# Graph attention with two layer norms on one core: no fill of the gathered tiles, another order of the first loads, and the last norm by halves on VectorE

## The chip, the cores and the metric

The kernel runs on one core of a Trainium2 chip. Its time is device microseconds of one launch of the whole program; lower is better. An execution that was profiled has a span too, from its first to its last instruction.

## The reference, cut

Eight graphs of 1500 nodes with 64 features, and a dense 0/1 adjacency with about two ones in a row (density 0.00133):

```python
# x (8, 1500, 64), adj (8, 1500, 1500), 4 heads of 16 outputs
def gat(h, a, kernel, attention_kernel, attention_kernel_2, bias):
    feats   = einsum('bnf,hfo->bhno', h, kernel)
    f_self  = einsum('bnf,hfd->hbnd', h, attention_kernel)
    f_other = einsum('bnf,hfd->hbdn', h, attention_kernel_2)
    masked  = a[None] * einsum('hbnd,hbdm->hbnm', f_self, f_other)
    masked  = where(masked >= 0, masked, 0.2 * masked) / sqrt(16) + where(a == 0, -1e9, 0)
    attn    = softmax(masked) * (a != 0)
    return relu(einsum('bhnm,bhmo->bhno', attn, feats) + bias)   # as (b, n, h*o)
x = layernorm(x + gat(x, adj, ...))
x = layernorm(x + (adj / clip(adj.sum(2), 1)) @ x)
```

## The kernel before, in words

A graph ("batch") is 12 tiles of 128 nodes, the last of 92. The kernel does no dense attention: from the adjacency it finds the few neighbours of each row and gathers their projected rows. Five instruction streams are written out by hand, one for each engine, and joined by semaphores; there is no planner, so the order in the code is the order on each engine.

For each batch: `load_x` brings x to `x_in`; `project` (TensorE) transposes it (L606) and multiplies it by `w_all`, the weights with the bias as 65th row (L617), ScalarE copies the result to `proj`, and `write_table` stores it to a table in DRAM. `load_adj` brings 12 tiles of adjacency through four places of `adj_in`; tile t waits until tile t-4 is transposed. `extract` transposes each tile (L629), ScalarE copies it as fp8 to `adjT` (L888), and TensorE multiplies by `key_mat` (L648), whose entries number the columns; VectorE takes the largest of these numbers as keys (`take_keys`, L1080). GpSimd gathers table rows by them (L525) into `gathered`. VectorE makes scores and weighted sums, TensorE returns the lists' sums to their rows, VectorE does the first norm. `aggregate` (L819) multiplies `adjT` by x1, split in three bf16 parts, in six groups of two tiles; VectorE adds the parts (L1390), ScalarE divides by the degree (L994). `finish`, `last_deviation`, `last_normalise` and `last_scale` are the second norm. For every batch but the last it is done beside the next batch's work; the last one's stands alone at the end.

Batch b+1's extraction runs beside batch b's attention. `dense` takes rows that fit no list; it runs under a branch and with these inputs no row takes it.

**The start.** VectorE fills PSUM (`ring`, `mid`, `misc`; `psum_cleared` after L1017), row F of `w_all` and of `xT` (L1018, L1019) and constants. GpSimd makes masks and numberings (`const_ready`, 16 in all, the last by L517), then fills `sq` (L518), both tiles `gathered` (L519, L520; 128 x 5248 f32 each) and `quarter_adj` (L521). After `const_ready` VectorE copies the identity to `spread` (L1045) and `ident_bf` (L1047), adds to `quarter_iota` (L1048), and builds `key_mat` (L1051 to L1062). The SP queue issues: three weights (L405), the bias after `pad_ready` 5 (which needs L1018), `w_self_pad` and `w_other_pad` (L410; only the dense branch reads them), batch 0's x, four tiles of adjacency, batch 1's x, two table rows, a zero store to `dense_x1_dram`, `write_table(batch0)`. TensorE begins so:

```python
pe.wait_ge(weights_in, 16 * 5); pe.wait_ge(bias_in, 16)
pe.wait_ge(const_ready, 16);    pe.wait_ge(psum_cleared, 1)
pe.wait_ge(spread_ready, 1)
pe.matmul(misc[:, 0:P], spread..., spread...)      # L596, then ScalarE copies it to same_row
pe.wait_ge(same_row_ready, 1)
pe.wait_ge(key_mat_ready, 1)
...
project(batch0)
extract(batch0, range(T))
```

**The end.** After the last group of `aggregate` VectorE subtracts (L1398) and takes the mean (L1400, L1402) over all 12 tiles; ScalarE squares and sums tile by tile (L913, 12 times two instructions), takes the root (L917); VectorE inverts (L1408) and makes the bias (L1409); ScalarE scales tile by tile (L923, 12 times); SP stores (L396).

Of the kernel before, what the change touches and what calls it, by code (L numbers as in the profile page):

```python
# [14 lines left out]
P = 128  # L15
# [19 lines left out]
def gat_resnorm_kernel(nc, x, adj, w_feat, w_self, w_other, bias, out):  # L35
# [35 lines left out]
    with ctx:  # L71
# [180 lines left out]

        weights_in, bias_in, const_ready, pad_ready, mask_ready, cleared, psum_cleared = (
# [37 lines left out]
        var_ready, std_ready = sem("var_ready"), sem("std_ready")  # L291
        mean_ready, last_squared, last_std_ready, last_step, scale_ready = (
# [109 lines left out]
        def _(sp):  # L402
# [6 lines left out]
            for dst, w in ((w_self_pad, w_self), (w_other_pad, w_other)):  # L409
                sp.dma_start(dst[:, :].rearrange("f (h o) -> f h o", h=HEADS)[:, :, 0:ATT],  # L410
                             w.rearrange("h f o -> f h o")).then_inc(weights_in, 16)
# [48 lines left out]
            load_x(batch1)  # L460
            sp.wait_ge(bias_in, 16)
            for p in range(2):
                sp.dma_start(table[p][0:1, :], w_all[F:F + 1, OTHER:SELF]).then_inc(dram_init, 16)
            sp.wait_ge(cleared, 4)
# [13 lines left out]
        def _(pool):  # L478
# [40 lines left out]
            pool.memset(gathered[0][:, :, :], 0.0).then_inc(cleared, 1)  # L519
            pool.memset(gathered[1][:, :, :], 0.0).then_inc(cleared, 1)  # L520
# [59 lines left out]
            pool.wait_ge(cleared, 4)  # L580
# [9 lines left out]
        def _(pe):  # L590
            pe.wait_ge(weights_in, 16 * 5)
# [3 lines left out]
            pe.wait_ge(spread_ready, 1)  # L595
            pe.matmul(misc[:, 0:P], spread[:, :, :].rearrange("k q r -> k (q r)"),  # L596
                      spread[:, :, :].rearrange("k q r -> k (q r)"), start=True, stop=True
                      ).then_inc(same_row_ps_ready, 1)
            pe.wait_ge(same_row_ready, 1)
            pe.wait_ge(key_mat_ready, 1)  # L600
# [255 lines left out]
            project(batch0)  # L856
            extract(batch0, range(T))
            rank_rows(batch0)
# [7 lines left out]
        def _(act):  # L866
# [43 lines left out]
            def last_deviation(b):  # L910
                act.wait_ge(mean_ready, b.j + 1)
                for t in range(T):
                    last = act.activation(sq[:, t, :], centred[:, t, :], ACT.Square, bias=last_stat[:, 0, t:t + 1],  # L913
                                          accum_out=last_stat[:, 1, t:t + 1])
                last.then_inc(last_squared, 1)
                act.wait_ge(last_squared, b.j + 1)
                act.activation(last_stat[:, 2, :], last_stat[:, 1, :], ACT.Sqrt, bias=eps[:, :], scale=1.0 / F  # L917
                               ).then_inc(last_std_ready, 1)

# [49 lines left out]
            def period(b, next_b, after_next):  # L969
                if next_b:  # L970
                    copy_adjT(next_b, range(EARLY, EARLY + 3))
                exponentials(b)
                if next_b:
                    copy_adjT(next_b, range(EARLY + 3, T))
                if b.j:
                    last_deviation(batches[b.j - 1])
                factors(b)
                if b.j:
                    last_normalise(batches[b.j - 1])
                if next_b:  # L980
                    copy_forward(next_b)
                if after_next:
                    copy_xT(after_next)
                    copy_proj(after_next, range(0, 3))
                root(b)
                if after_next:
                    copy_proj(after_next, range(3, T // 2))
                dense(b)
                for g in range(KG):
                    if after_next:  # L990
                        copy_adjT(after_next, (g,))
                    for t in (2 * g, 2 * g + 1):
                        act.wait_ge(agg_read, AGG0 + KG * b.j + g + 1)
                        act.activation(messages[:, t, :], messages[:, t, :], ACT.Identity,  # L994
                                       scale=inv_degree[:, t:t + 1]).then_inc(message_ready, 1)

            act.wait_ge(same_row_ps_ready, 1)
            act.copy(same_row[:, :], misc[:, 0:P]).then_inc(same_row_ready, 1)
# [3 lines left out]
            copy_proj(batch0, range(T // 2))  # L1002
            copy_adjT(batch0, range(T))
# [5 lines left out]
            last_deviation(batches[-1])  # L1009
            last_normalise(batches[-1])  # L1010
# [3 lines left out]
        def _(dve):  # L1014
            dve.memset(ring_flat[:, :, :], 0.0)
            dve.memset(mid[:, :, :], 0.0)
            dve.memset(misc[:, :], 0.0).then_inc(psum_cleared, 1)  # L1017
            dve.memset(w_all[F:F + 1, :], 0.0).then_inc(pad_ready, 1)  # L1018
            dve.memset(xT[F:F + 1, :], 1.0)  # L1019
            for p in range(2):  # L1020
                dve.memset(bases[p][:, 1:2], float(N * (p - 2)))
                for q in range(4):
                    dve.memset(bases[p][QROWS * q:QROWS * (q + 1), 0:1], float(4 * N * (p - 2) + q - 4))
# [380 lines left out]

            def last_scale(b):
# [130 lines left out]
            def period(b, next_b, after_next):  # L1536
# [38 lines left out]
                if after_next:  # L1575
                    take_keys(after_next, (0,))
                aggregate(b, range(3, 5))
# [6 lines left out]
                assert agg.count == STEPS_AGG, agg.count  # L1584
# [13 lines left out]
            last_scale(batches[-1])  # L1598
# [22 lines left out]
```

## Time and profile before

| | |
|---|---|
| time, median of 3 runs | 640.67 us (638.64 to 641.21) |
| the profiled execution's own time | 640.45 us |
| its span | 638.7 us |
| mean granted TensorE clock | 0.79 |
| busy share: PE, DVE, ACT, POOL | 67%, 66%, 49%, 62% |
| DMA | 112.16 MB, mean 176 GB/s |

No engine is busy throughout. The span has a start (0 to 32 us: fills, first loads, first projection), batch 0's extraction and gathers (32 to about 110 us), periods of about 70 us, and a tail after the last gather. Where the time goes is read from the chain of waits, the work that ended last followed back to its releaser, and from the timelines of the start and of the tail. PE is TensorE, PEld its weight load, DVE VectorE, ACT ScalarE, POOL GpSimd, SPq the queue from which SyncE issues transfers. "issue" is time in which an engine waited for nothing that the profile shows.

### The profile page before, as it was taken

How to read it: one execution, taken by the hardware profiler on the slowest of the kernel's cores; microseconds unless marked ns; L12 is line 12 of the kernel's file. 1: busy time of each engine (PE TensorE's matmuls, PEld its weight loads, DVE VectorE, ACT ScalarE, POOL GpSimd, SP SyncE). 2: the span in 40 equal slices, each digit the busy share in tenths (PEclk: the TensorE clock that was granted, in tenths of full speed). 3: DMA queues.
4: the chain of work that ended last, by engine and by line, in shares of the span. 5: the costliest groups of instructions: out<-in, count | busy, mean ns of one | idle time of the engine just before them, and what ended most of it. 6: DMA issues, size and time to landing. Idle time of an engine off the chain costs nothing.

```text
span 638.7 us, 13650 instructions
## 1 busy us (share of the span) xinstructions
PE 426.4 (67%) x5170; PEld 401.8 (63%) x5170; DVE 423.4 (66%) x1131; ACT 312.8 (49%) x631; POOL 395.9 (62%) x367
## 2 busy tenths in 40 slices
PE   0685663678964897679767996499658975371190
PEld 0674653668954797569756896489547975271190
DVE  8322631995599468966697569936995589867721
ACT  0264252314585366744673568436753577134315
POOL 8037677767775767857775767577767777570000
PEclk9998786766987598668976798659975997695686
DMA  5399289566968497848965796759693983221101
GB/s 158 112 318 328 85 253 235 135 217 153 263 179 267 101 237 225 264 87 232 274 208 145 187 283 169 223 132 241 201 285 93 222 247 68 68 47 28 27 2 25
DMA packets 75654, 112.16 MB, mean 176 GB/s; under 512 B 45796, under 2 KB 57798, under 8 KB 75558
## 3 DMA queue, kind: packets, MB, share of 16 engines
q1 hardware_dynamic: 64550, 87.85, 42.2%
q0 software_dynamic: 11008, 23.05, 20.1%
q8 instruction: 57, 0.93, 0.6%
q14 instruction: 39, 0.32, 0.2%
HBM read 101.26 MB, written 9.61 MB: 174 GB/s over the span
## 4 chain that ended last, share of the span: by engine, by line
PE 38%; DVE 31%; DMA 8%; issue 7%; ACT 6%; SPq 5%; POOL 3%; POOLq 1%; ACTq 0%; DVEq 0%
PE mid L819 15%; PE mid L617 8%; PE ring L629 5%; PE mid L648 5%; SPq L396 4%; ACT work L923 4%; DVE prod L1215 4%; POOL gathered L525 3%; DMA x_in<-in_x_dram 3%; PE mid L606 3%; DMA adj_in<-in_adj_dram 3%; DVE keys L1080 3%; DMA gathered<-table,quarter_index 3%; DVE prod L1205 2%; DVE score L1211 2%
## 5 line engine op out<-in xcount | busy, mean ns | idle before, releaser
L525 POOL DMA_INDIRECT gathered<-table,index x192 | 222.8, 1160 | 96.1 <-DVE index L1069 49.1
L888 ACT CAST adjT<-ring 128x1536 fp8e4<-128x1536 bf16 x96 | 133.9, 1406 | 87.9 <-PE ring L629 53.5
L819 PE MATMUL mid<-x_parts,adjT 128*128 128x192 bf16 (+3 forms) x1152 | 117.5, 264 | 24.4 <-DVE x_parts L1382 24.4
L819 PEld LDWEIGHTS mid<-x_parts,adjT 128*128 128x128 fp8e4 (+3 forms) x1152 | 108.8, 106 | 26.8 <-DVE x_parts L1382 24.6
L525 POOL DMA_INDIRECT gathered<-table,list_index x96 | 103.2, 1075 | 29.2 <-issue 28.6
L629 PE MATMUL ring<-ident_bf,adj_in 128*128 128x128 bf16 (+3 forms) x1152 | 88.6, 235 | 31.8 <-DMA adj_in<-in_adj_dram 22.4
L629 PEld LDWEIGHTS ring<-ident_bf,adj_in 128*128 128x128 bf16 (+3 forms) x1152 | 79.4, 110 | 38.8 <-DMA adj_in<-in_adj_dram 25.6
L648 PE MATMUL mid<-key_mat,adjT 128*128 128x128 f16 (+1 forms) x1248 | 92.5, 230 | 12.4 <-ACT adjT L888 11.7
L648 PEld LDWEIGHTS mid<-key_mat,adjT 128*128 128x128 fp8e4 (+1 forms) x1248 | 80.9, 104 | 15.8 <-issue 9.2
L1080 DVE MAX8 keys<-mid 128x8 f32<-128x252 f32 x96 | 36.0, 416 | 53.3 <-PE mid L648 53.3
L1390 DVE TENSOR_REDUCE prod<-mid 128x128 f32<-128x384 f32 x48 | 26.7, 556 | 62.9 <-PE mid L819 62.9
L617 PE MATMUL mid<-w_all,xT 65*128 65x192 f32 x192 | 59.8, 505 | 0.0
L994 ACT ACTIVATE prod<-prod,inv_degree 128x64 f32<-128x64 f32 x96 | 28.2, 340 | 62.8 <-DVE prod L1390 62.8
L617 PEld LDWEIGHTS mid<-w_all,xT 65*128 65x128 f32 x192 | 56.2, 314 | 0.7
L525 POOL DMA_INDIRECT gathered<-table,quarter_index x40 | 46.6, 1164 | 15.7 <-issue 11.0
L682 PE MATMUL ring<-states,onehot_g 128*128 128x72 bf16 x288 | 25.6, 219 | 21.8 <-DVE states L1294 21.8
L879 ACT COPY proj<-mid 128x384 f32<-128x384 f32 x48 | 22.8, 476 | 26.1 <-PE mid L617 26.0
L606 PE MATMUL mid<-ident,x_in 128*64 128x128 f32 x96 | 20.4, 397 | 21.9 <-DMA x_in<-in_x_dram 18.5
L1205 DVE TENSOR_TENSOR prod<-gathered,proj 128x1536 f32<-128x1536 f32 (+3 forms) x32 | 25.4, 834 | 14.5 <-DMA gathered<-table,quarter_index 14.5
L682 PEld LDWEIGHTS ring<-states,onehot_g 128*128 128x128 bf16 x288 | 19.1, 112 | 23.0 <-issue 23.0
L913 ACT ACTIVATE work<-work,last_stat 128x64 f32<-128x64 f32 x96 | 31.9, 335 | 2.2 <-DVE last_stat L1402 2.2
L923 ACT ACTIVATE work<-work,last_stat 128x64 f32<-128x64 f32 x96 | 32.6, 424 | 0.5 <-DVE last_stat L1409 0.5
(202 smaller groups left out, 716.0 us busy)
## 6 DMA issues: line engine op xcount, KB each, us to landing
adj_in<-in_adj_dram SPq DMA_DIRECT2D x88, 750.0 KB
table<-proj SPq DMA_DIRECT2D x8, 704.0 KB
adj_in<-in_adj_dram SPq DMA_DIRECT2D x8, 468.8 KB
gathered<-table,index POOLq DMA_INDIRECT x192
x_in<-in_x_dram SPq DMA_DIRECT2D x8, 352.0 KB
gathered<-in_x_dram SPq DMA_DIRECT2D x8, 352.0 KB
out_dram<-work SPq DMA_DIRECT2D x8, 352.0 KB
gathered<-table,list_index POOLq DMA_INDIRECT x96
```

Of the source, the lines that this page charges most:

```text
L525: pool.indirect_dma_start(dst, None, src, bass.IndirectOffsetOnAxis(ap=index, axis=0), bounds_check=last, oob_is_err=False).then_inc(semap ...
L606: last = pe.transpose(mid[0:F, t // 4, P * (t % 4):P * (t % 4) + ROWS[t]], x_in[b.p][0:ROWS[t], t, :], ident[0:ROWS[t], 0:ROWS[t]])
L617: last = pe.matmul(mid[0:ROWS[t], g % 3, 256 * (t % 2):256 * (t % 2) + C], xT[:, P * t:P * t + ROWS[t]], w_all[:, :], start=True, stop=True)
L629: last = pe.transpose(ring[0:ROWS[c], t % 2, c, 0:ROWS[t]], adj_high[0:ROWS[t], s, P * c:P * c + ROWS[c]], ident_bf[0:ROWS[t], 0:ROWS[t]])
L648: last = pe.matmul(mid[:, KEY_BANK[g], at:at + P], adjT[b.p][0:ROWS[c], c, P * t:P * t + P], key_mat[0:ROWS[c], i, :], start=(i == 0 or CH ...
L682: pe.matmul(returned[:, half, t - t0, :], onehot_g[:, t, :], states_upper[:, k, t // 3, :], start=(k == 0), stop=False)
L819: last = pe.matmul(mid[0:ROWS[t], g % 2, 256 * (t % 2):256 * (t % 2) + 3 * F], adjT[b.p][0:ROWS[c], c, P * t:P * t + ROWS[t]], x1_upper[0: ...
L888: act.copy(adjT[b.p][:, :, P * t:P * t + ROWS[t]], ring[:, t % 2, :, 0:ROWS[t]], saturate=False).then_inc(adjT_ready, 1)
L913: last = act.activation(sq[:, t, :], centred[:, t, :], ACT.Square, bias=last_stat[:, 0, t:t + 1], accum_out=last_stat[:, 1, t:t + 1])
L923: last = act.activation(y[:, t, :], centred[:, t, :], ACT.Identity, scale=last_stat[:, 3, t:t + 1], bias=last_stat[:, 4, t:t + 1])
L1080: dve.max(keys[:, t, :], bank[:, t % 2, :, 0:CLASSES])
L1205: return dve.tensor_tensor(prod[:, a0 * F:a1 * F].rearrange("p (t s f) -> p t s f", s=slots, f=F), gathered[b.p][:, a0:a1, OTHER:FEAT].rea ...
```

## The change

GpSimd no longer fills the two `gathered` tiles. VectorE's first five fills come in another order. The pads `w_self_pad` and `w_other_pad` are loaded after batch 1's x and counted by a semaphore of their own, which TensorE awaits before `extract(batch0)`. TensorE runs `project(batch0)` before the product of `spread` and before it waits for `key_mat`; ScalarE's copies follow that order. In the last period alone, the second norm is done for tiles 0 to 5 and 6 to 11 in turn, on VectorE, which squares, sums and scales; ScalarE takes only the two roots. The first half's moments stand between groups 3 and 4 of `aggregate`.

```diff
@@ sync @@
             sp.wait_ge(pad_ready, 5)
             sp.dma_start(w_all[F:F + 1, FEAT:SELF], bias...).then_inc(bias_in, 16)
-            for dst, w in ((w_self_pad, w_self), (w_other_pad, w_other)):
-                sp.dma_start(dst..., w.rearrange("h f o -> f h o")).then_inc(weights_in, 16)
...
             load_x(batch0)
             load_adj(batch0, range(4))
             load_x(batch1)
+            for dst, w in ((w_self_pad, w_self), (w_other_pad, w_other)):
+                sp.dma_start(dst..., w.rearrange("h f o -> f h o")).then_inc(pads_in, 16)
             sp.wait_ge(bias_in, 16)
...
-            sp.wait_ge(cleared, 4)
+            sp.wait_ge(cleared, 2)
@@ gpsimd @@
             pool.memset(sq, 0.0).then_inc(cleared, 1)
-            pool.memset(gathered[0][:, :, :], 0.0).then_inc(cleared, 1)
-            pool.memset(gathered[1][:, :, :], 0.0).then_inc(cleared, 1)
             pool.memset(quarter_adj[:, :], 0.0).then_inc(cleared, 1)
...
-            pool.wait_ge(cleared, 4)
+            pool.wait_ge(cleared, 2)
@@ tensor @@
-            pe.wait_ge(weights_in, 16 * 5)
+            pe.wait_ge(weights_in, 16 * 3)
             pe.wait_ge(bias_in, 16)
             pe.wait_ge(const_ready, 16)
             pe.wait_ge(psum_cleared, 1)
-            pe.wait_ge(spread_ready, 1)
-            pe.matmul(misc[:, 0:P], spread..., spread...).then_inc(same_row_ps_ready, 1)
-            pe.wait_ge(same_row_ready, 1)
-            pe.wait_ge(key_mat_ready, 1)
...
             project(batch0)
+            pe.wait_ge(spread_ready, 1)
+            pe.matmul(misc[:, 0:P], spread..., spread...).then_inc(same_row_ps_ready, 1)
+            pe.wait_ge(key_mat_ready, 1)
+            pe.wait_ge(pads_in, 32)
             extract(batch0, range(T))
+            pe.wait_ge(same_row_ready, 1)
             rank_rows(batch0)
@@ scalar @@
+            def last_root(n):
+                t0, t1 = HALVES[n]
+                act.wait_ge(half_var_ready, n + 1)
+                act.activation(last_stat[:, 2, t0:t1], last_stat[:, 1, t0:t1], ACT.Sqrt, bias=eps[:, :], scale=1.0 / F
+                               ).then_inc(half_std_ready, 1)
...
                 for g in range(KG):
                     if after_next:
                         copy_adjT(after_next, (g,))
+                    if not next_b and g == 5:
+                        last_root(0)
...
-            act.wait_ge(same_row_ps_ready, 1)
-            act.copy(same_row[:, :], misc[:, 0:P]).then_inc(same_row_ready, 1)
             act.wait_ge(const_ready, 16)
             copy_xT(batch0)
             copy_proj(batch0, range(T // 2))
+            act.wait_ge(same_row_ps_ready, 1)
+            act.copy(same_row[:, :], misc[:, 0:P]).then_inc(same_row_ready, 1)
             copy_adjT(batch0, range(T))
...
             pipeline(period)
-            last_deviation(batches[-1])
-            last_normalise(batches[-1])
+            last_root(1)
@@ vector @@
-            dve.memset(ring_flat[:, :, :], 0.0)
-            dve.memset(mid[:, :, :], 0.0)
-            dve.memset(misc[:, :], 0.0).then_inc(psum_cleared, 1)
             dve.memset(w_all[F:F + 1, :], 0.0).then_inc(pad_ready, 1)
             dve.memset(xT[F:F + 1, :], 1.0)
+            dve.memset(mid[:, :, :], 0.0)
+            dve.memset(ring_flat[:, :, :], 0.0)
+            dve.memset(misc[:, :], 0.0).then_inc(psum_cleared, 1)
...
+            def half_moments(b, s, n):
+                t0, t1 = HALVES[n]
+                v, wide = centred[:, t0:t1], [P, t1 - t0, F]
+                dve.wait_ge(message_ready, T * b.j + t1)
+                dve.wait_ge(y_stored, Y0 + 48 * b.j)
+                s.after(s(dve.tensor_tensor(v, x1[:, t0:t1, :], messages[:, t0:t1], ALU.subtract)))
+                s.after(s(dve.tensor_reduce(last_stat[:, 0, t0:t1], v, X, ALU.add)))
+                s.after(s(dve.tensor_scalar(last_stat[:, 0, t0:t1], last_stat[:, 0, t0:t1], 1.0 / F, None, ALU.mult)))
+                s.after(s(dve.tensor_tensor(v, v, last_stat[:, 0, t0:t1].unsqueeze(2).broadcast_to(wide), ALU.subtract)))
+                s.after(s(dve.tensor_tensor(u[:, t0:t1], v, v, ALU.mult)))
+                dve.tensor_reduce(last_stat[:, 1, t0:t1], u[:, t0:t1], X, ALU.add).then_inc(half_var_ready, 1)
+            def half_scale(s, n):
+                t0, t1 = HALVES[n]
+                v, wide = centred[:, t0:t1], [P, t1 - t0, F]
+                dve.wait_ge(half_std_ready, n + 1)
+                s.after(s(dve.reciprocal(last_stat[:, 3, t0:t1], last_stat[:, 2, t0:t1])))
+                return dve.tensor_tensor(v, v, last_stat[:, 3, t0:t1].unsqueeze(2).broadcast_to(wide), ALU.mult)
...
+                if not next_b:
+                    halves = Steps(dve, half_step, 0)
+                    aggregate(b, (3,))
+                    half_moments(b, halves, 0)
+                    aggregate(b, (4, 5))
+                    half_scale(halves, 0)
+                    half_moments(b, halves, 1)
+                    half_scale(halves, 1).then_inc(y_ready, 1)
+                    return
                 aggregate(b, range(3, 5))
...
             pipeline(period)
-            last_scale(batches[-1])
```

## Rows read from the trace of the kernel before

**Rows 1.** The page's part 4: shares of the span on the chain, by engine.

```profile
PE 38%; DVE 31%; DMA 8%; issue 7%; ACT 6%; SPq 5%; POOL 3%; POOLq 1%; ACTq 0%; DVEq 0%
```

**Rows 2.** Timeline, 0 to 22 us, DVE and POOL: start us, us, engine, line.

```profile
5.81 1.34 DVE L1019 MEMSET xT<- 1x1536 f32 x1 [0.27 <-issue]
...
6.51 0.85 POOL L517 MEMSET adjT<- 128x432 fp8e4 x2
...
7.99 4.47 POOL L519 MEMSET gathered<- 128x5248 f32 x1
...
11.57 5.73 DVE L1045 COPY spread<-ident 32x128 f32<-32x128 f32 x1
...
16.81 0.41 POOL L521 MEMSET quarter_adj<- 128x375 f32 x1
...
21.22 0.22 DVE L1062 SCALAR_TENSOR_TENSOR key_mat<-in_half,key_mat 128x13 f16<-128x13 f32 x1
```

**Rows 3.** Chain of waits, 17 to 45 us: start us, us, what.

```profile
17.45 0.77 PE misc L596 x2
...
21.60 2.68 PE mid L606 x12
24.28 7.74 PE mid L617 x24
32.02 1.29 PE ring L629 x12
...
37.04 7.25 DMA adj_in<-in_adj_dram
```

**Rows 4.** Timeline, SP's queue (start us, us of issuing), 0 to 62 us.

```profile
2.24 0.61 SPq L405 DMA_DIRECT2D w_all<-in_L_gnn_kernel_dram  x1
...
7.22 1.74 SPq L396 DMA_DIRECT2D x_in<-in_x_dram  x3
...
11.03 6.38 SPq L396 DMA_DIRECT2D x_in<-in_x_dram  x3
...
32.56 2.43 SPq L438 DMA_DIRECT2D table<-proj  x3
35.04 25.49 SPq L428 DMA_DIRECT2D adj_in<-in_adj_dram  x13
```

**Rows 5.** DMA view, 0 to 45 us: the last number is us to landing.

```profile
w_all<-in_L_gnn_kernel_dram SPq DMA_DIRECT2D x1, 16.0 KB, 2.2
```

**Rows 6.** Windows, TensorE: stretch, its us, busy (instructions), granted clock, DMA share, GB/s.

```profile
8.00:10.50 2.50, 0.00 (x0) 1.00 0.88 179
24.07:31.50 7.43, 7.43 (x26) 1.00 0.00 0
75.90:79.80 3.90, 3.90 (x26) 1.00 0.25 70
```

**Rows 7.** Timeline of the tail, 616 to 639 us.

```profile
618.33 0.56 DVE L1390 TENSOR_REDUCE prod<-mid 128x128 f32<-128x384 f32 x1 [1.50 <-PE mid L819]
...
622.45 0.56 DVE L1390 TENSOR_REDUCE prod<-mid 128x128 f32<-128x384 f32 x1 [1.50 <-PE mid L819]
...
629.96 0.30 ACT L917 ACTIVATE last_stat<-last_stat,eps 128x12 f32<-128x12 f32 x1
630.30 0.23 DVE L1408 RECIPROCAL last_stat<-last_stat 128x12 f32<-128x12 f32 x1 [4.49 <-ACT last_stat L917]
...
634.87 2.01 SPq L396 DMA_DIRECT2D out_dram<-work  x3
```

**Rows 8.** Chain of waits, 622 to 631 us: start us, us, what.

```profile
623.04 0.59 ACT prod L994 x2
...
625.85 4.09 ACT work L913 x24
```

**Rows 9.** The view of line 1378 (half-size operations), 604 to 610 us.

```profile
L1378 DVE TENSOR_TENSOR x_parts<-x_parts x2: 549/554/558, 605.8 to 606.3; 128x384 f32<-128x384 f32 x2
```

**Rows 10.** Groups by line, ACT: count | busy us, mean ns | idle before.

```profile
L917 ACT ACT_TABLE_LOAD x7 | 9.0, 1283 | 0.1
```

More of the change, by code:

```diff
@@ L251, in gat_resnorm_kernel @@
         d_list_ps = misc[:, 384:386]
+        pads_in = sem("pads_in")
         weights_in, bias_in, const_ready, pad_ready, mask_ready, cleared, psum_cleared = (
@@ L291, in gat_resnorm_kernel @@
         var_ready, std_ready = sem("var_ready"), sem("std_ready")
+        half_step, half_var_ready, half_std_ready = sem("half_step"), sem("half_var_ready"), sem("half_std_ready")
         mean_ready, last_squared, last_std_ready, last_step, scale_ready = (
@@ L408, in _ @@
             sp.dma_start(w_all[F:F + 1, FEAT:SELF], bias.rearrange("a b h o -> (a b) (h o)")).then_inc(bias_in, 16)
-            for dst, w in ((w_self_pad, w_self), (w_other_pad, w_other)):
-                sp.dma_start(dst[:, :].rearrange("f (h o) -> f h o", h=HEADS)[:, :, 0:ATT],
-                             w.rearrange("h f o -> f h o")).then_inc(weights_in, 16)
             def load_x(b):
@@ L460, in _ @@
             load_x(batch1)
+            for dst, w in ((w_self_pad, w_self), (w_other_pad, w_other)):
+                sp.dma_start(dst[:, :].rearrange("f (h o) -> f h o", h=HEADS)[:, :, 0:ATT],
+                             w.rearrange("h f o -> f h o")).then_inc(pads_in, 16)
             sp.wait_ge(bias_in, 16)
@@ L594, in _ @@
             pe.wait_ge(psum_cleared, 1)
-            pe.wait_ge(spread_ready, 1)
-            pe.matmul(misc[:, 0:P], spread[:, :, :].rearrange("k q r -> k (q r)"),
-                      spread[:, :, :].rearrange("k q r -> k (q r)"), start=True, stop=True
-                      ).then_inc(same_row_ps_ready, 1)
-            pe.wait_ge(same_row_ready, 1)
-            pe.wait_ge(key_mat_ready, 1)
             def project(b):
@@ L856, in _ @@
             project(batch0)
+            pe.wait_ge(spread_ready, 1)
+            pe.matmul(misc[:, 0:P], spread[:, :, :].rearrange("k q r -> k (q r)"),
+                      spread[:, :, :].rearrange("k q r -> k (q r)"), start=True, stop=True
+                      ).then_inc(same_row_ps_ready, 1)
+            pe.wait_ge(key_mat_ready, 1)
+            pe.wait_ge(pads_in, 32)
             extract(batch0, range(T))
+            pe.wait_ge(same_row_ready, 1)
             rank_rows(batch0)
@@ L1583, in period @@
                 finish(b, agg)
-                assert agg.count == STEPS_AGG, agg.count
+                assert agg.count == (STEPS_AGG if next_b else 1), agg.count
             batch0, batch1 = batches[:2]
```

## The prediction

> **What bounds the kernel now.** I read the chain of waits first. PE has 38% of it and VectorE 31% [rows 1]: no engine is the bound, and what counts is what each stretch waits for last. The change touches two stretches, the start and the tail; between them no instruction changes. So I read the start and the tail line by line and ask of the middle only whether it passes a shift on.
>
> The start. VectorE's two copies of the identity, the first of only 32 x 128, last from 11.57 to 17.30, while GpSimd's fills run from 7.99 to 17.22 [rows 2]. They end together: the copies stand still for as long as GpSimd fills. Behind them `key_mat` is ready at 21.44. TensorE does a small product at 17.45 and then nothing until 21.60, 0.16 us after `key_mat`; only then comes the first projection, 2.68 us of transposes and 7.74 us of products, to 32.02, when the first adjacency tile is transposed [rows 3]. The projection needs no `key_mat`. SP's queue waits for it too: the table's write goes out at 32.56, and the fifth adjacency tile follows it at 35.04 [rows 4]. From there the DMA engines carry the stretch (on the chain a transfer of 7.25 us follows a release by TensorE) [rows 3].
>
> The tail. The last aggregate sum is at 622.45 to 623.01, and the output's issue at 634.87 [rows 7]. In between lie only short dependent steps, two of them long: ScalarE's 24 instructions for the squares, 4.09 us [rows 8], and its 12 scalings, which fill most of what is left between the inverse (from 630.30) and the output's issue [rows 7].
>
> **The change, start.** (1) What `project(batch0)` waits for now. VectorE's five fills are the same in another order, so `psum_cleared` comes when the last of them ended before, at 7.15; `const_ready` comes with the end of L517, 7.36 [rows 2]. The third weight's issue ends at 2.85, and it lands 2.2 us after issue at the latest [rows 4, 5]. Row F of `w_all` is now VectorE's first and short fill, so the bias needn't wait for the PSUM fills, and the two pad loads no longer stand ahead of x: x is issued at 2.85 plus one short issue, about 3.25 (before 7.22, so 3.97 earlier). From 8.0 to 10.5 the DMA moved 179 GB/s x 2.5 us = 447 KB [rows 6], which is x's 375 KB, the pads' 32 and the first of the adjacency; so x landed some 3.3 us after its first issue. Its last small part is issued 1.74 us in and needs about 2.2 more. New landing: 6.6 to 7.2. The last condition is thus `const_ready`, and TensorE starts at about 7.5, against 21.60: 14.1 us earlier.
>
> (2) The projection takes 2.68 + 7.74 = 10.42 us as before, to 17.9. Behind it the small product costs 0.77 [rows 3], where it had been before the projection; the copy to `same_row` is hidden beside the first transposes. The first transpose starts at 18.65 instead of 32.02: 13.35 earlier for TensorE, but 14.1 for ScalarE's copies of the projection and so for SP's table write (18.45 instead of 32.56) and the tiles behind it.
>
> (3) The waits that were added ahead of `extract`. `key_mat`: without the fills the two copies need some 0.4 us instead of 5.73 (the larger has 128 elements per partition, and a 384-element operation takes 0.55 [rows 9]), then 17.30 to 21.44 = 4.14 us as before, so 11.57 + 0.4 + 4.14 = 16.1, 2.5 us before it is wanted. Pads: SP is held 6.38 us at batch 1's x by its own backlog [rows 4]; all of this moves 3.97 earlier, to 13.45. Two issues of 0.61 follow and 2.2 to landing: about 17, allowing nothing for a longer queue. Slack 1.6 us; all of `extract` and all engines behind it would wait if it were late. The two table rows, the zero store and the table write are queued behind the pads on SP; they are three short issues, an estimated 1 to 2 us by the 0.61 of a weight, so SP is free by about 16.5, and the table write waits for ScalarE until 18.45 anyway. `cleared` 2 comes at about 8.5. The first gather needs keys, far later.
>
> (4) Does the middle pass it on? Nothing there depends on an absolute time. TensorE's 0.75 us are lost at the first tiles alone: from the fifth tile on it waits for transfers, which are issued 14.1 us earlier. Bounds 13.3 and 14.2; I take 13.9, near the upper end, since the DMA engines, which now start 14.1 earlier, carry the stretch.
>
> **The change, tail** (on the old time axis). The moments of half 0 begin at 618.33 + 0.56 + 0.03 = 618.92; ScalarE's messages for groups 0 to 2 are long done. Each half's moments are five wide operations of 384 elements and one small. The trace shows wide ones at 0.55 each, but two together end 1.03 after the first began, so 0.5 to 0.58 each with the step between them; I take 0.53, and 0.20 for the small one: 2.85, to 621.77. Group 4 is then summed 1.4 us late (ends 622.36). Its bank is not written again, and group 5 of TensorE waits only for group 3's sum; group 5 is summed at 622.45 as before [rows 7], if the moments take under 2.95. ScalarE: group 4's messages 0.59 to 622.98, root of half 0 0.31 to 623.3, group 5's messages to 623.9. VectorE: from 623.32 inverse 0.25, scaling 0.53, to 624.1; moments of half 1 2.85, to 626.95; root 0.33, inverse 0.25, scaling 0.53, to 628.1 (root and inverse as in [rows 7]). Output issued at 628.13 instead of 634.87: 6.7 us earlier. Removed are 24 + 12 ScalarE instructions; seven wide VectorE operations stand in their place, all on the path. Bounds: seven times 0.05 either way, and 0.5 more if group 5 slips: 6.0 to 7.1. The store itself (2.01 us of issuing) stays.
>
> The Trainium skill, "VectorE: DVE Perf Modes", section on the TRN2 errata, says that an operation reading SBUF pays a fixed extra latency, so cutting in halves costs more in all than it saves: here it speaks against the change, since 12 wide operations replace six. With its figure of 58 cycles beside one cycle an element a half operation would be an estimated 0.46 us and the tail gain 7.2; the rows' 0.55 decides.
>
> **Sum.** Against the profiled execution's own 640.45: 640.45 - 13.9 - 6.7 = 619.85. That execution lies 0.2 under the median of the three runs, 640.67; I give 619.8. Own range, from the bounds and the runs' spread of about 1.3 either way: 618.0 to 621.9.
>
> **The rivals.**
> A, setup stays long: the copies' 5.7 us are not the fills' doing. Then `key_mat` stays at 21.44, the first transpose starts at 21.5 instead of 32.02 and the start gives 10.5: 623.2. Against it: both copies end within 0.1 us of the last fill. Chance 0.06.
> B, a faster projection: in the start 26 products took 7.43 us, and from 75.9 on, as many matmuls take 3.90, both under a printed clock of 1.00 [rows 6]. By their durations the first ran at 1.2 GHz and the second at 2.4, so the clock printed for the start is not to be trusted. If TensorE reached 2.4 early, the projection would end some 5 us sooner, but then `key_mat` (16.1) decides: 2.5 more gained, 617.3. Against it: in the old start 10 us of unbroken fp32 work did not raise it. Chance 0.06.
> The Trainium skill, "TensorE: Matmul & The Clock Gate", section "What's actually happening", has it that the low clock is the default and activity releases it, which by itself would make B the rule; the old start's durations speak against that for this fp32 work.
> C, the tail's roots load tables: each root in the periods has a load of 1.28 us ahead [rows 10], seven in all; the eighth, last one has none. If the new order brings one ahead of each root, 2 x 1.28 = 2.6 are lost: 622.4. Chance 0.06.
> D, slower than before: TensorE's clock. PE holds 38% of the chain, 243 us, at a mean of 0.79, that is 192 us of full clock. If the shifted phases of work and idle let the clock fall in the seven periods, the gain is gone where these 192 us take 264, a mean of 0.73; at 0.70 they take 274, and the time is 619.8 + 31 = 651. For it: the clock is a third of the matter and changes many times in a run. Against it: the middle's order and gaps are unchanged, and three runs lie within 2.6 us. Chance 0.03.
>
> **How the numbers follow.** Forecast 0.79, A 0.06, B 0.06, C 0.06, D 0.03. The range takes in A, B and C and the spread: 616.5 to 624.0. About 0.5%, 3.2 us, is what a measurement can tell from no change. Forecast, A, B and C are all faster by over that: 0.96. Between the cases, where much of the start's and the tail's gain is lost, 0.01; slower 0.03.
>
> **What would show it.** In the new profile: `spread`'s copy under 0.4 us; L606's successor starts at 7.4 to 7.7; last projection copy near 18.4; first transpose near 18.7, with `key_mat` done at 16; table write issued at 18.5; the fifth adjacency tile issued near 21 instead of 35.04. In the tail, from the end of the last aggregate sum to the output's issue 5.1 us instead of 11.9, and no table load there. It would be wrong if pads or x land late (TensorE idle before the projection or before the first transpose), if half operations take 0.6 or more, or if the mean granted clock moves by over 0.02.

## The result and the profile after

The changed kernel takes 621.63 us (median of 4 runs, 619.12 to 621.85), the kernel before 639.65 in the same comparison: ratio 0.971, 95% interval 0.967 to 0.975. It is faster, 18.0 us by the medians; 619.8 was predicted, in a range of 616.5 to 624.0. The gain was put at 20.6 (13.9 for the start, 6.7 for the tail). The profiled executions' spans differ by more, 638.7 to 617.4, that is 21.3 us; why, is a point of its own below.

The head of the page, and the chain by engine (as [rows 1]):

```profile
span 617.4 us, 13626 instructions
...
PE 38%; DVE 29%; DMA 11%; issue 6%; ACT 5%; SPq 5%; POOL 3%; POOLq 1%; ACTq 0%; DVEq 0%
```

The timeline of the start (start us, us, engine, line), which answers to [rows 2 to 4]:

```profile
2.90 0.50 SPq L410 DMA_DIRECT2D w_all<-in_L_gnn_bias_dram  x1
...
3.44 1.55 SPq L398 DMA_DIRECT2D x_in<-in_x_dram  x3
...
7.03 6.72 SPq L398 DMA_DIRECT2D x_in<-in_x_dram  x3
...
7.58 2.68 PE L600 MATMUL mid<-ident,x_in 128*64 128x128 f32 x12 [7.58 <-POOL adjT L519]
...
8.69 1.28 ACT L873 ACT_TABLE_LOAD   x1 [8.69 <-PE mid L600]
...
10.71 8.02 PE L611 MATMUL mid<-w_all,xT 65*128 65x192 f32 x24 [0.46 <-ACT xT L873]
...
11.52 0.21 DVE L1054 COPY spread<-ident 32x128 f32<-32x128 f32 x1
...
14.44 0.62 SPq L461 DMA_DIRECT2D w_other_pad<-nn_attention_kernel_dram  x1
...
15.72 0.22 DVE L1071 SCALAR_TENSOR_TENSOR key_mat<-in_half,key_mat 128x13 f16<-128x13 f32 x1
...
19.27 2.43 SPq L437 DMA_DIRECT2D table<-proj  x3
...
19.38 2.74 PE L623 MATMUL ring<-ident_bf,adj_in 128*128 128x128 bf16 x24
```

The queue issues x at 3.44, and TensorE starts at 7.58, released by the last fill behind `const_ready`. `spread`'s copy takes 0.21 us instead of 5.73, and `key_mat` is ready at 15.94. The table write goes out at 19.27 instead of 32.56, 13.3 us earlier. One thing was not foreseen: ScalarE's table load at 8.69. It stands behind ScalarE's first waits now, between the first transposes and its first copy, so that TensorE stands idle for 0.46 us before the products start at 10.71.

The DMA view of the start (last number: us to landing), the second pad:

```profile
w_other_pad<-nn_attention_kernel_dram SPq DMA_DIRECT2D x1, 16.0 KB, 3.8
```

Issued at 14.44, it lands at 18.2, 1.2 us before TensorE wants it; the working had it land at about 17.

The timeline of the tail, which answers to [rows 7, 8]:

```profile
604.10 0.55 DVE L1420 TENSOR_TENSOR work<-x_parts,prod 128x384 f32<-128x384 f32 x1
...
606.67 0.55 DVE L1425 TENSOR_REDUCE last_stat<-work 128x6 f32<-128x384 f32 x1
607.14 1.17 DVE L1399 TENSOR_REDUCE prod<-mid 128x128 f32<-128x384 f32 x2
...
608.21 0.28 ACT L925 ACTIVATE last_stat<-last_stat,eps 128x6 f32<-128x6 f32 x1
608.40 0.57 ACT L1004 ACTIVATE prod<-prod,inv_degree 128x64 f32<-128x64 f32 x2
608.53 0.19 DVE L1431 RECIPROCAL last_stat<-last_stat 128x6 f32<-128x6 f32 x1 [0.22 <-ACT last_stat L925]
...
609.23 0.55 DVE L1420 TENSOR_TENSOR work<-x_parts,prod 128x384 f32<-128x384 f32 x1
...
611.79 0.55 DVE L1425 TENSOR_REDUCE last_stat<-work 128x6 f32<-128x384 f32 x1
612.38 0.30 ACT L925 ACTIVATE last_stat<-last_stat,eps 128x6 f32<-128x6 f32 x1 [3.41 <-DVE last_stat L1425]
...
613.53 2.01 SPq L398 DMA_DIRECT2D out_dram<-work  x3
```

From the end of the last sum (607.14 + 1.17 = 608.31) to the store's issue at 613.53 it is 5.22 us; in the kernel before 623.01 to 634.87, 11.86. The gain is 6.64. Half 0's moments take 604.10 to 607.22, 3.12 us. Group 4's sum comes late, and group 5's follows at once, but that one ends no later than it would have without the moments ahead of it.

### The profile page after: what moved, and what is told of

It is laid out like the page before. It is cut to its first block, busy times and chain, and to the rows that moved or that the text cites. A ratio compares the mean times of both kernels' runs of the same rounds, so it can differ in the third digit from the quotient of the medians.

```text
span 617.4 us, 13626 instructions
## 1 busy us (share of the span) xinstructions
PE 422.8 (68%) x5170; PEld 397.8 (64%) x5170; DVE 423.0 (69%) x1142; ACT 304.3 (49%) x596; POOL 384.8 (62%) x365
## 4 chain that ended last, share of the span: by engine, by line
PE 38%; DVE 29%; DMA 11%; issue 6%; ACT 5%; SPq 5%; POOL 3%; POOLq 1%; ACTq 0%; DVEq 0%
PE mid L813 15%; PE mid L611 8%; PE ring L623 6%; PE mid L642 5%; SPq L398 4%; DMA adj_in<-in_adj_dram 4%; DMA x_in<-in_x_dram 3%; DVE prod L1224 3%; ACT work L931 3%; POOL gathered L525 3%; DMA gathered<-table,quarter_index 3%; DVE keys L1089 3%; PE mid L600 3%; DVE prod L1214 2%; DVE score L1220 2%
## 5 line engine op out<-in xcount | busy, mean ns | idle before, releaser
L813 PEld LDWEIGHTS mid<-x_parts,adjT 128*128 128x128 fp8e4 (+3 forms) x1152 | 107.5, 105 | 27.2 <-DVE x_parts L1391 24.7
L1089 DVE MAX8 keys<-mid 128x8 f32<-128x252 f32 x96 | 36.0, 416 | 45.5 <-PE mid L642 44.8
L611 PE MATMUL mid<-w_all,xT 65*128 65x192 f32 x192 | 56.4, 482 | 0.5 <-ACT xT L873 0.5
L611 PEld LDWEIGHTS mid<-w_all,xT 65*128 65x128 f32 x192 | 52.9, 297 | 1.5 <-ACT xT L873 0.8
L525 POOL DMA_INDIRECT gathered<-table,quarter_index x40 | 44.1, 1102 | 15.2 <-issue 11.3
L600 PE MATMUL mid<-ident,x_in 128*64 128x128 f32 x96 | 19.2, 379 | 26.3 <-DMA x_in<-in_x_dram 18.8
L600 PEld LDWEIGHTS mid<-ident,x_in 128*64 128x64 f32 x96 | 14.1, 155 | 29.5 <-DMA x_in<-in_x_dram 19.7
L525 POOL DMA_INDIRECT quarter_adj<-in_adj_dram,quarter_load x8 | 8.0, 997 | 34.7 <-DVE quarter_load L1170 34.7
```

Of the source, the lines that this page charges most:

```text
L525: pool.indirect_dma_start(dst, None, src, bass.IndirectOffsetOnAxis(ap=index, axis=0), bounds_check=last, oob_is_err=False).then_inc(semap ...
L600: last = pe.transpose(mid[0:F, t // 4, P * (t % 4):P * (t % 4) + ROWS[t]], x_in[b.p][0:ROWS[t], t, :], ident[0:ROWS[t], 0:ROWS[t]])
L611: last = pe.matmul(mid[0:ROWS[t], g % 3, 256 * (t % 2):256 * (t % 2) + C], xT[:, P * t:P * t + ROWS[t]], w_all[:, :], start=True, stop=True)
L813: last = pe.matmul(mid[0:ROWS[t], g % 2, 256 * (t % 2):256 * (t % 2) + 3 * F], adjT[b.p][0:ROWS[c], c, P * t:P * t + ROWS[t]], x1_upper[0: ...
L1089: dve.max(keys[:, t, :], bank[:, t % 2, :, 0:CLASSES])
```

## The experiments

A projection's "products" are the 24 matmuls of `x` by `w_all`, once per batch. The first ones are ahead of the table write. They come at two speeds, which answer to the two levels of TensorE's clock, 1.2 and 2.4 GHz (the windows further down have both). Counted from the end of the transposes, as in [rows 3], they take 7.7 us at the low level, and 4.5 to 4.6 where they run mostly at the high one; counted from their own start, as in the timelines, 7.9 to 8.0 and 4.7 to 4.8. Batch 0's projection is the first, batch 1's the second. Some edits below are shown shortened. Gains in us beside a ratio are worked out from the ratio, unless the medians are named.

**The whole change again**, and then each part alone. First the whole, unedited.

> The whole change again, to size its gain better and to see whether the middle passes the start's shift on. Theory (the shift passes whole): 13.3 us earlier at the first table write, 13 to 15 at every later landmark, 6.7 in the tail, so 20 us less than before. Rival (the middle swallows a part: TensorE's clock or the DMA engines fall back): the first table write is again 13.3 earlier, but the last period's first root comes only 11 or less earlier, and the whole gains 18 or less.

620.99 us against 638.08 (ratio 0.973, interval 0.968 to 0.978), 17.2 us less, from 14.0 to 20.2. The table write is again at 19.27; ScalarE's root of the first norm in the last period comes at 593.05, 11.2 us ahead of 604.28 in the kernel before, though in the profile above it was 590.41, 13.9 ahead. So up to that root the middle took 2 us of the shift in this profile, and in the other none.

**The start alone.** The tail's part undone:

```diff
-                if not next_b: ... (the last norm by halves)
-            last_root(1)
+            last_deviation(batches[-1])
+            last_normalise(batches[-1])
```

> The start's part alone; the last norm as before. Theory: 13.3 us less than before, and the tail from the last sum to the store's issue takes 11.9 us. Rival (the start's shift is diluted in the middle): 10 us or less.

626.76 us, ratio 0.985 (0.980 to 0.990): 9.7 us less, from 6.6 to 12.8; by the medians 11.3. The table write is at 19.28 and the last sum to the store's issue takes 11.86 us, as expected; the last root comes 15.2 ahead in the profile. So the times speak for the rival's 10 (the interval leaves 13.3 out by 0.5), and the profile, which is of the fastest of the six runs, for 13.3. This stays open.

**The tail alone**, on the kernel before:

```diff
+                if not next_b: ... (the last norm by halves)
-            last_deviation(batches[-1])
-            last_normalise(batches[-1])
+            last_root(1)
```

> The last norm by halves on VectorE alone; the start as before. Theory: 6.6 us less than before, with 5.2 us from the last sum to the store's issue. If the two parts together give less than the sum of the parts alone, they share a cost; theory says the gains add.

630.56 us, ratio 0.991 (0.987 to 0.995): 5.9 us less, 3.4 to 8.3; by the medians 7.5. From the last sum to the issue it is 5.21 us. The parts alone give 9.7 + 5.9 = 15.6 and by the medians 18.8, the whole 17.2 and 17.1 in the same comparison: they add, within what can be told. This profile has something else in it: the start, which was not touched, ended 3.2 us sooner than in the kernel before (table write 29.34 instead of 32.56), since its first products took 4.5 us and not 7.7. By batch 1's table write, at 80.79, nothing of that was left: the three profiles of the kernel before have it at 79.6 to 81.1.

**Only the fills taken away:**

```diff
-            pool.memset(gathered[0][:, :, :], 0.0).then_inc(cleared, 1)
-            pool.memset(gathered[1][:, :, :], 0.0).then_inc(cleared, 1)
```

> Only the two fills of the gathered tiles are taken away; order of loads, fills and projection as before. Theory (GpSimd's fills hold VectorE's copies of the identity): the first copy takes 0.2 us instead of 5.7, the key matrix is done near 16.0 instead of 21.4, the projection starts 5.4 us earlier and the whole gains 5 us. Rival (the copies are slow for a reason of their own): copy still 5.7 us, no gain.

632.98 us, ratio 0.993 (0.990 to 0.997): 4.4 us less, 2.2 to 6.6; 5.1 by the medians. Its timeline of the start:

```profile
11.57 0.21 DVE L1043 COPY spread<-ident 32x128 f32<-32x128 f32 x1
...
15.78 0.22 DVE L1060 SCALAR_TENSOR_TENSOR key_mat<-in_half,key_mat 128x13 f16<-128x13 f32 x1
...
18.63 4.68 PE L615 MATMUL mid<-w_all,xT 65*128 65x192 f32 x24
...
23.84 2.43 SPq L438 DMA_DIRECT2D table<-proj  x3
```

The copy takes 0.21 us and `key_mat` is ready 5.4 us sooner, at 16.00. So it was GpSimd's fills that held VectorE. The table write is 8.7 us earlier; the other 3.3 us come again from products of 4.5.

**The fills put back** into the changed kernel:

```diff
+            pool.memset(gathered[0][:, :, :], 0.0).then_inc(cleared, 1)
+            pool.memset(gathered[1][:, :, :], 0.0).then_inc(cleared, 1)
```

> The changed kernel with the two fills of the gathered tiles put back. Theory: the key matrix is again done at 21.3 instead of 15.9, but now only the first transposes wait for it, not the projection: 2 us later at the first transpose (21.5 instead of 19.4), the table write unchanged at 19.3, so 1 to 2 us more in all. Rival (the fills are the larger part of the gain, as before the change): 5 us more.

621.78 us, ratio 0.973 (0.969 to 0.977), against 0.973 for the whole change: no loss that can be measured. The rival's 5 us are out; the 1 to 2 us of the theory are too little for these intervals. The timeline:

```profile
11.52 1.03 DVE L1056 COPY spread<-ident 32x128 f32<-32x128 f32 x1
...
12.86 4.50 DVE L1062 TENSOR_SCALAR in_half<-node 128x6 f32<-128x6 f32 x1
...
19.29 2.43 SPq L437 DMA_DIRECT2D table<-proj  x3
...
21.00 0.22 DVE L1073 SCALAR_TENSOR_TENSOR key_mat<-in_half,key_mat 128x13 f16<-128x13 f32 x1
...
21.33 2.74 PE L625 MATMUL ring<-ident_bf,adj_in 128*128 128x128 bf16 x24 [1.87 <-DVEq L1075]
```

`key_mat` is at 21.22 again, and the first transpose waits for it, 1.95 us longer than without the fills. It isn't `spread`'s copy that is held here: it gets done between the two fills (1.03 us), and the second fill holds an operation of six elements per partition, `in_half`, for 4.50. The third profile of the kernel before, which is unedited, shows the same (copy 0.98, `in_half` 4.50), the other two 5.73 and 0.15. What is held changes from run to run, and `key_mat` is ready at 21.2 to 21.4 either way. The table write stays at 19.29, and the 2 us are made up on the way: the last adjacency tile of batch 0 is transposed from 45.8 on, against 44.8 to 45.9 in the four profiles with the new start, the late table load and no fills. So the fills are worth 5 us where the projection stands behind `key_mat` and nothing that the times can tell where it doesn't.

**The last norm on VectorE, over all 12 tiles at once**, behind the last sum:

```diff
-                t0, t1 = HALVES[n]
+                t0, t1 = 0, T
```

> The changed kernel, but the last norm on VectorE over all 12 tiles at once, behind the last aggregate sum. Theory: five wide operations of 0.98, one small 0.2, root 0.33, inverse 0.25, scaling 0.97 and the messages' 0.6 are 7.3 us from the last sum to the store's issue, against 5.2 by halves and 11.9 on ScalarE: so the change of engine gives 4.6 of the tail's 6.7 us and the halves 2.1. Rival (halving costs as much as it saves): 5.5 or less.

622.31 us, ratio 0.975 (0.971 to 0.979), not to be told from the change by its time. The timeline tells it:

```profile
611.01 0.56 DVE L1397 TENSOR_REDUCE prod<-mid 128x128 f32<-128x384 f32 x1 [1.50 <-PE mid L813]
...
612.22 0.96 DVE L1418 TENSOR_TENSOR work<-x_parts,prod 128x768 f32<-128x768 f32 x1 [0.65 <-ACT prod L1002]
...
617.38 0.30 ACT L925 ACTIVATE last_stat<-last_stat,eps 128x12 f32<-128x12 f32 x1 [5.19 <-DVE last_stat L1423]
...
618.96 2.02 SPq L398 DMA_DIRECT2D out_dram<-work  x3
```

From the last sum's end, 611.57, to the issue, 618.96, it is 7.39 us. So of the tail's 6.64 us the change of engine gives 11.86 - 7.39 = 4.47 and the halves 2.17.

**ScalarE's table loaded early**, by a copy of one element per partition ahead of its other work. The copy has a short wait of its own, for the fill of what it reads. This kernel was run in two comparisons:

```diff
+            dve.memset(warm[:, 0:1], 0.0).then_inc(warm_ready, 1)
+            act.wait_ge(warm_ready, 1)
+            act.copy(warm[:, 1:2], warm[:, 0:1])
             act.wait_ge(const_ready, 16)
```

> The changed kernel with a one-element copy on ScalarE ahead of its first wait, so that its table is loaded before the transposes are done. Theory: the 1.28 us load is no longer between the first transposes and ScalarE's first copy, TensorE's 0.46 us of waiting for it go, and the table write comes at 18.8 instead of 19.27: 0.5 us less in all, too little for the times to tell. Rival (the wait is for the copies themselves): products again start at 10.7.

617.22 us, ratio 0.967 (0.963 to 0.971): 20.6 us less than the kernel before by the medians, where 0.5 more than the change was expected. The timeline:

```profile
0.80 1.28 ACT L1009 ACT_TABLE_LOAD   x1 [0.80 <-PEq L1652]
...
8.18 2.68 PE L601 MATMUL mid<-ident,x_in 128*64 128x128 f32 x12 [8.18 <-DMA x_in<-in_x_dram]
...
10.65 4.84 PE L612 MATMUL mid<-w_all,xT 65*128 65x192 f32 x24
...
15.96 0.22 DVE L1075 SCALAR_TENSOR_TENSOR key_mat<-in_half,key_mat 128x13 f16<-128x13 f32 x1
16.37 2.87 SPq L438 DMA_DIRECT2D table<-proj  x3
...
18.03 1.89 PE L624 MATMUL ring<-ident_bf,adj_in 128*128 128x128 bf16 x24 [2.13 <-issue]
```

The products follow the transposes without a gap and take 4.84 us. The table write is issued at 16.37, right behind the short issues on SP's queue, and the first transpose waits to 18.03 although `key_mat` was ready at 16.18. The second pad is issued at 14.06 here and 3.9 us under way, so it lands at 17.96.

> The kernel with ScalarE's table loaded early, once more. Theory G: its products again take 4.5 to 4.9 us without a gap before them, the table write comes at 16.4 instead of 19.3, and it is again 3 to 4 us faster than the changed kernel (617 against 621). Rival: products of 7.7 us, and a gain under 1 us.

618.45 us, ratio 0.969 (0.965 to 0.972). Products of 4.68 us from 10.06 on, table write at 15.91, first transpose at 18.07. The two together put the early table at about 3 us (617.22 and 618.45 against 620.99 and 621.63), though the intervals still overlap.

**TensorE kept busy before its first work**, by 44 products of zeros. For them VectorE fills `misc` before `mid` and `ring`:

```diff
+            pe.wait_ge(warm_in, 2)
+            for _ in range(44):
+                pe.matmul(misc[:, 0:P], warm_tile[:, :], warm_tile[:, :], start=True, stop=True)
             pe.wait_ge(weights_in, 16 * 3)
```

> The changed kernel with 44 small bf16 products of zeros on TensorE from about 2.5 to 7.3 us, while it would wait for the constants. Theory (the first projection runs at the lower clock level since TensorE has stood idle before it; the kernel before gets the higher level in some executions, where its products take 4.5 instead of 7.7 us): the 24 products take 4 to 4.7 us instead of 8.0, the table write comes 3 us earlier (16.2, then bound by SP's own queue) and the first transpose near 16.2 (bound by the key matrix), so 3 us less in all. Rival (fp32 products from the start are slow whatever ran before, and the fast cases are chance): products still take 8.0 us, no gain.

```profile
1.97 4.80 PE L594 MATMUL misc<-warm_tile 128*128 128x128 bf16 x44 [1.97 <-DVE misc L1030]
...
8.24 1.44 PE L604 MATMUL mid<-ident,x_in 128*64 128x128 f32 x12 [1.48 <-DMA x_in<-in_x_dram]
...
8.93 1.28 ACT L877 ACT_TABLE_LOAD   x1 [8.93 <-PE mid L604]
...
10.94 5.66 PE L615 MATMUL mid<-w_all,xT 65*128 65x192 f32 x24 [1.26 <-ACT xT L877]
```

The transposes take 1.44 us instead of 2.68; the table load then leaves TensorE idle for 1.26 us, and the products take 5.66, between what they take at the two levels. The table write is 2.1 us earlier, but the time is 622.88, ratio 0.977 (0.973 to 0.981): nothing gained. The rival (slow whatever ran before) doesn't fit this one profile, and the theory is wrong in its sum.

**The kernel before, profiled twice more**, unedited.

> The kernel before, unchanged, for another look at its first projection. Theory G (the late table load, which parts the first transposes from the first product by 0.46 us, keeps TensorE at the low level through the changed kernel's projection; the kernel before has no such gap, so its 24 products take 4.5 us in most executions): 4.5 us, table write at 29.3. Rival (one level or the other by chance, in either kernel): 4.5 or 7.7 us, equally likely.

> The same once more, since one look can't tell a frequency. Theory G: 4.5 us and the table write at 29.3 in this one too; rival: either.

Products of 7.7 us in both, table writes at 32.56 and 32.34. Theory G was that only the gap before the products keeps the clock low, and that the kernel before mostly has the high level. It fell: the first products take 7.7 us in all three profiles of that kernel. TensorE's start is the same in the kernel with the tail alone, and there they took 4.5.

**All together**: the early table, the product of `spread` behind the third tile, three parts of four tiles in the last norm, and the store in two parts.

```diff
+        THIRDS = ((0, 4), (4, 8), (8, 12))
...
+            extract(batch0, range(T), spread_rows)
+                    aggregate(b, (1,));   half_moments(b, thirds, 0)
+                    aggregate(b, (2, 3)); half_scale(thirds, 0); half_moments(b, thirds, 1)
+                    aggregate(b, (4, 5)); half_scale(thirds, 1)     # y_ready: tiles 0 to 7
+                    half_moments(b, thirds, 2); half_scale(thirds, 2)
```

> The table loaded early, the product of spread moved behind the third transposed tile, the last norm in three parts of four tiles with two of them beside the last sums, and the store in two parts. Theory: 3 us from the start as in the run with the early table, 0.5 from the product's place, 1.3 in the tail (from the last sum to the last store's issue 4.0 instead of 5.2): 616 us. If the level of the clock is chance, 619.

614.67 us, ratio 0.964 (0.959 to 0.968): the fastest here, though its interval overlaps those of the early table alone. 616 us had been expected, or 619 if the level of the clock is chance. In its profile the first products ran at the low level all the same:

```profile
7.58 2.68 PE L611 MATMUL mid<-ident,x_in 128*64 128x128 f32 x12 [7.58 <-POOL adjT L530]
10.05 7.94 PE L622 MATMUL mid<-w_all,xT 65*128 65x192 f32 x24
...
18.54 2.43 SPq L439 DMA_DIRECT2D table<-proj  x3
```

The tail:

```profile
608.25 1.18 DVE L1418 TENSOR_REDUCE prod<-mid 128x128 f32<-128x384 f32 x2
...
610.00 0.39 SPq L479 DMA_DIRECT2D out_dram<-work  x1
...
613.57 1.36 SPq L485 DMA_DIRECT2D out_dram<-work  x3
```

From the last sum's end, 609.43, to the last store's issue, 613.57, it is 4.14 us instead of 5.22, and the issuing ends after 1.36 instead of 2.01.

## Why the prediction held, point by point

The mechanism is the one forecast, and the sum of its terms is 0.7 us too high: 13.3 and 6.6 where it had 13.9 and 6.7. The times gave 18.0 of the 20.6 forecast: 0.7 of the 2.6 us between them are these terms, the rest is within the intervals. The predicted and the measured time lie only 1.8 us apart, and 0.8 of that closeness is luck: the kernel before took 639.65 in the comparison and not the 640.45 that the sum started from.

**Where the projection starts** (7.5): right, 7.58, released by `const_ready`. The margin was thinner than worked out. x was put at 6.6 to 7.2; in one profile with the early table TensorE waited for x to 8.18, and in the run with the 44 products to 8.24.

**The projection's length and the product behind it** (10.42 and 0.77 us, first transpose at 18.65): this is the term that was mis-sized. From TensorE's first transpose to the table write it is 11.69 us now and was 10.96 (21.60 to 32.56): 0.73 more, for a table load that the working had left out. The last kernel above shows the size: the same low level, no load there, and 7.58 to 18.54 is 10.96 again. ScalarE's first copy had loaded the table at 0.80; that copy has one wait ahead of it, and so has the early copy, whose load is at 0.80 too. In the changed kernel two waits stand ahead of the first copy, and the load comes at 8.69, behind the first transposes. Why one wait lets the load go ahead and two don't, no run shows. I moved the copy in my working and not what hung on it. The start gave 13.3 us at the table write (32.56 to 19.27), where 14.1 was worked out, and 12.4 at the first transpose of `adj_in` (31.82 to 19.38 in the timelines), where 13.35 was. The 13.9 that I took is above both. That TensorE makes up what it loses there, as the working had it, is borne out: the last tile of batch 0 is transposed from 44.8 and 44.9 us on in the two profiles of the changed kernel, and from 58.6 to 59.2 on in the three of the kernel before, some 14 us earlier.

**The added waits.** `key_mat` at 15.94 (16.1 worked out). The pads were called 1.6 us early and were 1.2, since they need 3.8 us behind batch 1's x and not 2.2. With products at the high level they are what is late next, and `extract` doesn't even read them.

**The tail** (6.7): right, 6.64. A wide half operation steps by 0.59 us and not by 0.53, so the moments of half 1 took 3.11 and not 2.85; what stands ahead of them (root, inverse, scaling of half 0) took 0.92 from the last sum and not 1.09, since the root was done sooner and the next operation begins before the scaling ends; what stands behind them took 1.19, where 1.18 was worked out. Together 5.22 against 5.12. Half 0's moments overran the 2.95 us that I allowed, and still group 5's sum ended at 608.31, where 603.63 + 2 x 2.06 + 0.56 = 608.31 has it without any slip.

**Whether the middle passes the shift on.** 13.1 to 13.3 us are seen at the first table write between the changed kernel's two profiles and the three of the kernel before, and 6.6 in the tail, which is 19.7 to 19.9; the times gave 17 to 18. That lies within their intervals (15.8 to 21.4 and 14.0 to 20.2), so nothing need be missing. Over the three profiles of the kernel before and the five with the new start and the late table load, batch 1's table write is 13.5 us earlier on average, batch 6's 13.4, batch 7's 12.0, and the last root of the first norm 11.6. But within one group that root scatters by 3.5 to 4.8 us, so whether the last batches take 1 to 2 us of the shift stays open.

The windows show something that varies in the middle. Two projections of the changed kernel, then three of the kernel before in its second profile (TensorE busy, granted clock, DMA share, GB/s):

```profile
126.20:134.20 8.00, 8.00 (x26) 0.50 0.29 59
265.50:269.90 4.40, 4.40 (x26) 0.93 0.24 48
```

```profile
24.30:32.00 7.70, 7.70 (x26) 1.00 0.00 0
139.40:143.40 4.00, 4.00 (x25) 1.00 0.19 51
274.80:282.70 7.90, 7.90 (x26) 0.50 0.28 56
```

The same 24 products take 8.0 us at a granted clock of 0.50 (1.2 GHz), or 4.0 to 4.4 in these windows at 0.93 to 1.00 (2.4 GHz). The window of the start prints 1.00 with the long duration. Batch 1's products, which follow other TensorE work, are at the high level in all 14 profiles; of the other seven projections none to two are in any profile, at places that change from run to run. What such a fast projection is worth depends on its place. Where batch 2's is fast (five profiles), its table write follows batch 1's after 65.3 to 66.4 us; where it is slow (nine), after 69.1 to 71.5. Batch 4's in the changed kernel's first profile bought nothing: from batch 3's table write to batch 5's it is 137.0 us there, and 136.2 in the repeat, where that projection is slow. Those two profiles (617.4 and 619.7 us) are 2.2 us apart by batch 2's table write already, with both slow up to there apart from batch 1's. So the 21.3 us between the two recorded profiles, against 18.0 in the times, aren't explained by counting fast projections; against the other two profiles of the kernel before, 634.6 and 636.4, the same profile of 617.4 gives 17.2 and 19.0. One profile of each is simply too few.

With the gap of the table load, the first products ran at the low level in five profiles of five; without it and without 44 products ahead (old start or early table) in four of eight, and in the other four at the high level for the most part. That the gap is the cause isn't shown: so few profiles can't tell it from chance.

**The rivals.** A (the copies slow by themselves) is refuted by the run without fills. B, the projection at 2.4 GHz, came true in other kernels than the forecast's: not in the changed kernel, whose products took 8.0 us in all its profiles, but in four others. It was priced at 2.5 us more, and the early table, of which 0.73 us are the load itself at the table write, gained about 3. That the start printed a clock of 1.00 for both speeds was a true warning: here the durations decide. The rule of the Trainium skill that activity releases the low clock ("TensorE: Matmul & The Clock Gate", "What's actually happening") is borne out by the transposes of 1.44 us behind 44 products, but not as a rule for this start: without those, the fp32 transposes and products of the kernel before, 10.4 us without a gap, stayed slow in three profiles of three, and in the kernels with only the tail or only the fills changed the same work went over to the high level. C didn't happen: the tail has no table load; the table load that cost was in the start. D, a lower clock in the periods, didn't either: the mean granted clock was 0.79 before and 0.80 and 0.78 after.

The prediction let the errata section of the Trainium skill's page "VectorE: DVE Perf Modes", by which each operation pays a fixed extra, speak against the halves. The extra is there, 0.55 us for a half operation instead of 0.48 for half of 0.96, and here the halves still gain 2.2 us, because half of the work stands beside sums that TensorE has yet to deliver.

## What to carry to other kernels

Ask of each early wait who needs it: moving the first projection ahead of a constant that it doesn't read was worth far more than making the constant sooner, and once it was moved, the sooner constant was worth nothing measurable. When an instruction is moved on ScalarE, its table load can move too; look for it in the new timeline, and give the load an instruction of its own ahead of the long waits. A reduction chain at the end is best cut so that only its last part stands behind the last input.

## What was not expected

A fill on GpSimd can hold VectorE's small fp32 operations until it ends, 5.7 us for 0.21 us of work in one execution and 4.5 for 0.15 in another, while VectorE's own fills beside it ran on (1.06 us each with the fills and without). ScalarE's late table load cost 0.73 us at the table write and about 3 in the times; the rest goes with a clock level that nobody chose, and its cause isn't shown. And the same 24 fp32 products take about 8 or 4 to 4.8 us from one execution to the next, which is worth 4 us at batch 2 and nothing at batch 4, while the runs of any one kernel here spread by 3 to 13 us. To size a single edit, a fixed landmark close behind it in each trace said more than the medians.
